# Sorted token rows gathered by a token list in place of scattered rows, and six of eight mixing batches moved behind the expert pairs

**Trace summary.** One profiled execution on the slowest core, in us unless ns is written; L12 is line 12 of the kernel. 1 busy time (PEld: TensorE's weight loads), 2 busy tenths in 40 slices (PEclk: granted clock), 3 DMA queues, 4 the chain that ended last, 5 costly groups with the idle time before them and its releaser, 6 DMA issues.

```text
span 686.8 us, 13205 instructions
## 1 busy us (share of the span) xinstructions
PE 592.4 (86%) x3695; PEld 461.5 (67%) x3695; DVE 409.6 (60%) x1516; ACT 433.9 (63%) x1199; POOL 316.2 (46%) x274
## 2 busy tenths in 40 slices
PE   2567499943899999979989999999999999999886
PEld 1556388831566877766776777777777777778665
DVE  7645365513687675867655655665556556654565
ACT  1745566622686777656866776767777767777452
POOL 3477700024888663337876333333323322335872
PEclk9999799985599999978989999999999999999898
DMA  9611223241011000001211000110001000000121
GB/s 329 252 51 46 74 70 88 74 140 46 17 31 28 21 1 2 1 1 62 68 38 36 7 18 14 32 32 16 17 28 28 24 18 24 28 12 21 51 74 47
DMA packets 33076, 33.75 MB, mean 49 GB/s; under 512 B 4512, under 2 KB 28992, under 8 KB 32240
## 3 DMA queue, kind: packets, MB, share of 16 engines
q1 hardware_dynamic: 28912, 24.52, 11.3%
q0 software_dynamic: 4096, 8.40, 4.2%
HBM read 19.85 MB, written 13.04 MB: 48 GB/s over the span
## 4 chain that ended last, share of the span: by engine, by line
PE 72%; DVE 14%; issue 6%; ACT 3%; POOL 2%; DMA 2%; SPq 0%; DVEq 0%; ACTq 0%; POOLq 0%
PE b_upB L1638 11%; PE b_last L1653 9%; PE b_upB L1625 5%; PE b_last L1521 5%; PE b_rest L1702 4%; PE b_rest L1496 4%; PE b_last L1341 3%; PE b_rest L1464 3%; PE b_upA L1341 3%; PE b_rest L1673 2%; PE b_upA L1572 2%; PE b_upA L1343 2%; PE b_upA L1342 2%; PE b_last L1343 2%; PE b_last L1342 2%
## 5 line engine op out<-in xcount | busy, mean ns | idle before, releaser
L524 POOL TENSOR_TENSOR rn<-ss,halves 128x8 f32<-128x8 f32 x64 | 108.2, 1691 | 227.9 <-DVE ss L1223 226.0
L797 ACT ACTIVATE prb<-prb,mneg 128x130 f32<-128x130 f32 (+1 forms) x256 | 115.1, 451 | 98.4 <-DVE mneg L1285 97.3
L1285 DVE CUSTOM_DVE_ANT_0 prb<-b_upB,bias 128x130 f32<-128x130 f32 (+1 forms) x256 | 84.2, 357 | 148.7 <-PE b_upB L1638 147.5
L1653 PEld LDWEIGHTS b_last<-v,prT 128*128 128x128 f32 x768 | 102.5, 196 | 9.8 <-DVE qs_all L1271 3.3
L1638 PE MATMUL b_upB<-qkT 64*128 64x258 f32 (+1 forms) x512 | 97.3, 385 | 11.1 <-DVE pnT L1295 10.8
L1653 PE MATMUL b_last<-v,prT 128*128 128x64 f32 x768 | 103.4, 272 | 0.7 <-DVE qs_all L1271 0.4
L473 POOL DMA_INDIRECT sorted_rows<-xf_all,pos x64 | 66.8, 1043 | 27.2 <-issue 17.2
L1638 PEld LDWEIGHTS b_upB<-qkT 64*128 64x128 f32 x512 | 49.2, 191 | 40.6 <-issue 23.2
L806 ACT ACTIVATE prT<-b_rest 128x512 f32<-128x512 f32 (+1 forms) x128 | 61.2, 478 | 5.7 <-PE b_rest L1702 5.0
L1702 PE MATMUL b_rest<-cst,prb 128*128 128x128 f32 x384 | 64.0, 276 | 0.0
L504 POOL DMA_INDIRECT taken<-expert_rows,pos x32 | 31.7, 990 | 69.9 <-DMA expert_rows<-moe_buf 61.3
(11 more groups left out here) (279 smaller groups left out, 1252.2 us busy)
## 6 DMA issues: line engine op xcount, KB each, us to landing
moe_buf<-sorted_rows SPq DMA_DIRECT2D x20, 128.0 KB, 2.5
expert_rows<-moe_buf SPq DMA_DIRECT2D x20, 128.0 KB, 1.8
moe_buf<-sorted_rows SPq DMA_DIRECT2D x39, 64.0 KB, 1.9
expert_rows<-moe_buf SPq DMA_DIRECT2D x39, 64.0 KB, 1.5
sorted_rows<-v SPq DMA_DIRECT2D x2, 1024.0 KB, 6.6
bias<-w_up SPq DMA_DIRECT2D x1, 2048.0 KB, 13.8
down<-w_dn SPq DMA_DIRECT2D x2, 1024.0 KB, 9.3
moe_buf<-w_up SPq DMA_DIRECT2D x4, 512.0 KB, 4.0
```

Of the source, the lines that this page charges most:

```text
L524: nc.gpsimd.tensor_tensor(rn[hs], ss[hs], halves[:], ALU.pow).then_inc(pool_root, 1)
L797: nc.scalar.activation(prb[k % 3][:, i, 0:n], prb[k % 3][:, i, 0:n], ACT.Exp, scale=-1.0, bias=mneg[:, qt, h:h + 1], accum_out=lsum[:, qt, ...
L1285: nc.vector.tensor_tensor_reduce(prb[k % 3][:, i, 0:n], b_sim[i][:, 0:n], bias[:, h, KEYS - n:KEYS], 1.0, FMAX, ALU.add, ALU.min, mneg[:, ...
L1653: ins = nc.tensor.matmul(b_pv[:, at:at + DH1], prT[k % 3][:, i, c * P:(c + 1) * P], v[:, c, h * DH1:(h + 1) * DH1], start=(k % 4 == 0 and ...
```

**Timings so far.**

| what | value |
|---|---|
| median time | 691.65 us |
| the profiled execution's own time, and its span | 688.57 us, 686.8 us |
| PE, DVE, ACT, POOL busy | 592.4, 409.6, 433.9, 316.2 us |
| first and last scatter of layer 0, mean of the 64 scatters | issue at 34.13 us, done at 76.55 us; 1.043 us |
| distance of two scatters in a row | 1.27 us (42.01 to 43.28 us) |
| last of eight mixing products (the one with the output weights) | 72.4 us |
| PE's 20 pairs | 82.8 to 146 us, 2.95 us each |
| granted clock, mean of the span | 0.938 |

**Task.**

```python
x = L0_attn_x                                   # (8, 256, 128)
xn = layernorm(x)
# layer 0 attention: 4 heads of 32, on its own layernorm of xn
q, k, v = split(xn2 @ w_qkv);  k = softmax(k, over tokens)
context = einsum('bnhd,bnhe->bhde', k, v);  out = (q * 32**-0.5) @ context @ w_out + b_out + xn
# layer 0 MoE: router on rms_norm(xn); for each token its two experts
up = xf @ w_up[id].T;  h = u * silu(gate);  down = h @ w_down[id].T;  sum of weights * down, + xn
x = x + attention + moe
xn = layernorm(x)
x = x + L1_attention(xn) + L1_moe(xn)           # 16 heads of 64, alibi, 2 null keys; grouped top 2 of 8
```

**Modification.** Layer by layer, the normal rows are stored in token order, without zeroing. From the row numbers DVE makes a lane (the low 7 bits) and a tile (the rest); for each of the 32 columns of tokens it compares lanes with 0 to 127, and PE multiplies that 128x128 table with a 128x40 table of token numbers, so that the sum over 32 matmuls lists the source token of each sorted row. GpSimd then gathers each sorted tile straight into SBUF (two gathers a pair in layer 0, one a tile in layer 1). Only batches 0 and 1 are mixed ahead of the pairs; batches 2 to 7 are mixed in 11 ticks behind the last pair, and `late_mixing` has no tick left for the attention steps. The splits of the attention weights, the alibi biases and the null values move into the pairs. The first expert tile of layer 1 moves from step 55 to step 47, and its weight splits from steps 38 to 47 to steps 20 to 29.

```diff
+EARLY = 2
...
-        sorted_rows = nc.dram_tensor("sorted_rows", (ROWS, D), F32, kind="Internal").ap()
+        normal_rows = [nc.dram_tensor(f"normal_rows{i}", (TILES * P, D), F32, kind="Internal").ap() for i in range(2)]
...
+        def mix_room(g):
+            return used_z if g < EARLY else used_v
+
+        def keT(g):
+            return mix_room(g)[:, g % 3 * S:(g % 3 + 1) * S]
...
+        def xaT_of(g):
+
+            return qkT[:, (B + g) * S:(B + g + 1) * S] if g < EARLY else prT_all[:, (g - EARLY) * S:(g - EARLY + 1) * S]
...
+        named = moe_buf[:, 0:2 * TILES * SLOTS].rearrange("p (c t) -> p c t", t=SLOTS)
...
-        mix_ring = [*turn_ring, b_pv, b_front]
+        mix_bank = [b_gate, b_up, b_gate, b_up, *b_sim, b_pv, b_y]
+        b_source = [b_prT[:, 64:64 + SLOTS], b_gate[:, 256:256 + SLOTS]]
...
-        TILE0 = 3 * STEPS + 7
+        TILE0 = 3 * STEPS - 1
...
-        SPLIT_AT = [38, 41, 44, 47]
+        SPLIT_AT = [20, 23, 26, 29]
         ROUTE0 = 2 * STEPS - 4
-        SCATTER0 = 2 * STEPS + 6
+        MIX_AHEAD, MIX_STEP = 11, -13
+        SOURCE0 = 2 * STEPS + 6
+        CHUNK = 4
+        CHUNKS = 2 * TILES // CHUNK
...
-            sp.wait_ge(zero_set, 1)
-            flat_rows = sorted_rows.rearrange("(p r) d -> p (r d)", p=P)
-            for at in range(0, ROWS * D // P, 2 * HD1):
-                n = min(2 * HD1, ROWS * D // P - at)
-                sp.dma_start(flat_rows[:, at:at + n], zeros[:, 0:n]).then_inc(zero_in, 16)
...
-            def load_rows(s):
-
-                if s >= 4:
-                    sp.wait_ge(pair_pe["turn"], s - 3)
-                sp.dma_start(rows_in[s % 4], sorted_rows[2 * s * P:2 * (s + 1) * P].rearrange("(t p) d -> p t d", p=P))\
-                    .then_inc(rows_loaded[s % 4], 16)
...
+            def keep_rows(layer, tiles):
+
+                sp.dma_start(normal_rows[layer].rearrange("(i p) d -> p i d", p=P)[:, tiles], xf_all[:, tiles]).then_inc(kept[layer], 16)
+
+            for h in range(2):
+                sp.wait_ge(xf_set, h + 1)
+                keep_rows(0, half_tiles(h))
+            for s in range(PAIRS):
...
+            for b in range(B):
+                sp.wait_ge(xn_set, b + 1)
+                keep_rows(1, slice(T * b, T * b + T))
...
-            def scatter(layer, c):
-
-                k, i = divmod(c, TILES)
-                nc.gpsimd.indirect_dma_start(out=sorted_rows, out_offset=bass.IndirectOffsetOnAxis(ap=pos[layer][:, k, i:i + 1], axis=0),
-                                             in_=xf_all[:, i], in_offset=None).then_inc(scattered[layer], 16)
-
-            pool.wait_ge(*ROUTED("pos"))
-            for c in range(2 * TILES):
-                scatter(0, c)
-
-            pool.wait_ge(scattered[0], 16 * 2 * TILES)
+            pool.wait_ge(acc_set, 1)
+            pool.wait_ge(small_in, 16)
+            for at in range(0, TILES, 4):
+                nc.gpsimd.tensor_tensor(acc_all[:, at:at + 4], acc_all[:, at:at + 4], b_out.unsqueeze(1).to_broadcast([P, 4, D]), ALU.add)\
+                    .then_inc(bias_added, 1)
...
+            def sorted_tile(layer, i, at, room, sem):
+
+                nc.gpsimd.indirect_dma_start(out=room, out_offset=None, in_=normal_rows[layer],
+                                             in_offset=bass.IndirectOffsetOnAxis(ap=source[layer][:, at:at + 1], axis=0)).then_inc(sem, 16)
+
+            def pair_rows(s):
+
+                if s >= 4:
+                    pool.wait_ge(pair_pe["turn"], s - 3)
+                for t in range(2):
+                    sorted_tile(0, s, 2 * s + t, rows_in[s % 4][:, t], rows_loaded[s % 4])
+
+            pool.wait_ge(kept[0], 32)
+            pool.wait_ge(*ROUTED("source"))
+            for s in range(4):
+                pair_rows(s)
...
+            for s in range(4, PAIRS):
+                pair_rows(s)
...
-            def scatters(s):
-
-                p = s - SCATTER0
-                if p == 0:
-                    pool.wait_ge(*ROUTED("pos", 1))
-                if 0 <= p < TILES:
-                    for c in range(2 * p, 2 * p + 2):
-                        scatter(1, c)
-                if p == TILES - 1:
-                    pool.wait_ge(scattered[1], 16 * 2 * TILES)
+            def tile_rows(s):
+
+                if s == SOURCE0 + 1:
+                    pool.wait_ge(*ROUTED("marked", 1))
+                    nc.gpsimd.tensor_tensor(named, named, token_names(), ALU.mult).then_inc(named_set, 1)
+                if s == SOURCE0 + 7:
+                    pool.wait_ge(kept[1], 16 * B)
+                    pool.wait_ge(*ROUTED("source", 1))
+                    for i in range(4):
+                        sorted_tile(1, i, i, tile_in[i % 4], rows_loaded[i % 4])
...
+                for i in tile_at(s, 1):
+                    if i + 4 < TILES1:
+                        pool.wait_ge(tile_pe["turn"], i + 1)
+                        sorted_tile(1, i + 4, i + 4, tile_in[i % 4], rows_loaded[i % 4])
...
+            for tick in range(EARLY + 5):
+                mixing(tick, range(EARLY))
+                if tick < 4:
+                    split_up(0, tick)
...
+                if s in (2, 4):
+                    split_qk(s // 2 - 1)
+                if s == 5:
+                    null_values()
+                if 6 <= s < 14:
+                    biases(range(2 * (s - 6), 2 * (s - 5)))
+            for tick in range(EARLY, EARLY + MIX_AHEAD):
+                mixing(tick, range(EARLY, B))
+
+            def late_mixing(s):
+                if MIX_STEP <= s < MIX_STEP + B + 5 - EARLY - MIX_AHEAD:
+                    mixing(EARLY + MIX_AHEAD + s - MIX_STEP, range(EARLY, B))
...
+            def where(layer):
+
+                f = routes[layer]
+                flat_pos = pos[layer][:].rearrange("p k i -> p (k i)")
+                dve.wait_ge(*ROUTED("pos", layer))
+                nc.vector.tensor_scalar(where_u[:, 0], flat_pos, P - 1, None, ALU.bitwise_and).then_inc(*f("lane"))
+                nc.vector.tensor_scalar(where_u[:, 1], flat_pos, 7, None, ALU.logical_shift_right).then_inc(*f("tile"))
+                dve.wait_ge(*ROUTED("tile", layer))
+                nc.vector.tensor_copy(where_f[:], where_u[:]).then_inc(*f("where"))
+
+            def mark_tiles(layer):
+
+                dve.wait_ge(*ROUTED("where", layer))
+                if layer:
+                    dve.wait_ge(up_lo[1], 4)
+                nc.vector.tensor_tensor(named, lanes[:, 0:SLOTS].unsqueeze(1).to_broadcast([P, 2 * TILES, SLOTS]),
+                                        where_f[:, 1].unsqueeze(2).to_broadcast([P, 2 * TILES, SLOTS]), ALU.is_equal).then_inc(*routes[layer]("marked"))
+
+            def lane_chunk(layer, q):
+
+                dve.wait_ge(*ROUTED("where", layer))
+                if q >= 2 or layer:
+                    dve.wait_ge(lanes_read, layer * CHUNKS + q - 1)
+                nc.vector.tensor_tensor(lane_room(q), lanes.unsqueeze(1).to_broadcast([P, CHUNK, P]),
+                                        where_f[:, 0, CHUNK * q:CHUNK * q + CHUNK].unsqueeze(2).to_broadcast([P, CHUNK, P]), ALU.is_equal)\
+                    .then_inc(lane_hit, 1)
+
+            def sources(layer):
+
+                dve.wait_ge(lanes_read, (layer + 1) * CHUNKS)
+                nc.vector.tensor_copy(source[layer][:], b_source[layer]).then_inc(*routes[layer]("source"))
...
+            where(0)
+            mark_tiles(0)
+            dve.wait_ge(*ROUTED("marked"))
+            nc.vector.tensor_tensor(named, named, token_names(), ALU.mult).then_inc(named_set, 1)
+            for q in range(CHUNKS):
+                lane_chunk(0, q)
+            sources(0)
...
+            for tick in range(EARLY + 5):
+                mixing(tick, range(EARLY))
+                if 1 <= tick < 5:
+                    split_up(0, tick - 1)
+            null_norms()
...
+                if s in (3, 5):
+                    split_qk(s // 2 - 1)
...
+            for tick in range(EARLY, EARLY + MIX_AHEAD):
+                mixing(tick, range(EARLY, B))
...
-                dve.wait_ge(bias_added, TILES // 4)
+                dve.wait_ge(mix_dve["add"], b + 1)
...
+                if s == SOURCE0:
+                    where(1)
+                if s == SOURCE0 + 1:
+                    mark_tiles(1)
+                for q in chunks_at(s):
+                    lane_chunk(1, q)
+                if s == SOURCE0 + 6:
+                    sources(1)
+                    slots(1)
+                    route1_part(15)
...
+                    if g == EARLY:
+                        pe.wait_ge(pair_dve["hid"], PAIRS)
+                        pe.wait_ge(pair_act["out"], PAIRS)
...
+            def sources(layer, q):
+
+                pe.wait_ge(lane_hit, layer * CHUNKS + q + 1)
+                if q == 0:
+                    pe.wait_ge(named_set, layer + 1)
+                for c in range(CHUNK):
+                    k = CHUNK * q + c
```

(106 more changed lines are left out.)

131 lines of the change are left out of this document (43 added, 88 removed).

**Effect.** Slower: a run takes 2.2% more time than it did.

| | before | after | ratio, 95% interval |
|---|---|---|---|
| first comparison, median of 10 executions each | 691.79 us | 717.32 us | 1.0222 (1.0177 to 1.0267) |
| second comparison, one chip, 13 and 4 executions | 694.25 us | 717.65 us | 1.0324 (1.0229 to 1.0419) |

The change makes the kernel slower, by 2.2 and 3.2% in the ratios and by 3.7 and 3.4% between the medians; 680 to 699 us was forecast. The ratios compare the fast executions of each kernel alone, in the first comparison 4 of the changed kernel's 10, and these are the ones in which TensorE's granted clock was highest (704.95 us at a mean of 0.947, 709.78 at 0.943, but 720.36 at 0.924).

What follows compares the result with a forecast made beforehand. Bounds: the first pair's wait for scatters, PE in the pairs, store, gathers and norm, then PE nine tenths busy. Terms -19 + 1.5 + 13 - 2 + 5 = -1.5, about -2.5 with x loads: 689 us, between 680 and 699.

Steps and rivals of the forecast that it cites:

- a large gain before the pairs: Before the first transposed pair: scatters and their loads leave the path, so it comes 19 us sooner.
- three losses: 1.5 us beside the pairs, 13 us in mixing behind them, 5 us in layer 1's matmuls.
- two small gains: 2 us from partly avoiding the 0.5 clock behind the pairs; x loads without zeroing stores move the sum from -1.5 to -2.5.
- Layer 1: In layer 1 the 32 list matmuls, 0.21 us each warm, come onto the full PE: 5 us lost.
- the earlier tiles change nothing: In layer 1, moving the expert tiles earlier was claimed to cost or gain nothing.
- The first pair: Start of layer 0's pairs: list ready near 47.5 us, about 14 us more DVE work, first pair near 62 us.
- The pairs: During the pairs: biases and splits fit mostly into idle time of ACT and DVE, 1.5 us lost.
- Two gathers a pair keep up: During the pairs: two gather issues cost POOL 2.5 us against a pair's 2.95 us, so they keep up.
- Mixing behind the pairs: Last pair to first attention transpose: 3.2 us a tick, 29 us against 16 before, 13 us lost.
- The clock behind the pairs: Behind the pairs PE stays busier, so the 0.5 clock after it is partly avoided: 2 us gained.
- The x loads without the zeroing stores: At the start: x loads no longer beside zeroing stores, taking the sum from -1.5 to about -2.5 us.

**Why the prediction was wrong.**

The forecast was 689 us, the sum of a large gain before the pairs, three losses and two small gains. The measured medians are 717.32 and 717.65 us, the ratios 1.0222 in one comparison and 1.0324 in the other. The main cause is layer 1's part of the change: with it alone put back the kernel took 697.02 us, beside 717.65 us for the changed kernel and 694.25 us for the kernel before on the same chip. By the ratios, 1.0058 (1.0026 to 1.0091) with layer 1 put back, that is three quarters of the loss in one comparison and four fifths in the other. Inside it the largest piece of work is the token list of layer 1, above all its 32 matmuls on TensorE. In attention steps 40 to 48, counted at full clock (length less half of the time at the half level, an estimate), the changed kernel took 36.7 us, without the matmuls 31.8, without DVE's lane tables too 30.0, and the kernel before 28.5. In the whole time the ratio was 1.0174 (1.0139 to 1.0210) without the matmuls and 1.0152 (1.0087 to 1.0218) without the tables too: clear of the second comparison's 1.0324 (1.0229 to 1.0419), not of the first's 1.0222 (1.0177 to 1.0267). So the size of that piece stays open, 0.5 or 1.5% for the matmuls; the changed kernel's own time moves with the clock it is granted.

**Layer 1, forecast 5 us lost, measured 20.6 us.** This is the step that failed most, and it is a term of the sum that was mis-sized for three reasons.
- The forecast priced the 32 matmuls at 0.21 us, 7 us in all, and let a part vanish in idle time. There was little: before, PE was busy for 12.85 us of the 14.0 us of attention steps 40 to 44, where the list is built. The 24 matmuls in them and their tables add 4.8 us at full clock, and the last eight, 1.91 us, come in the next steps. These 6.7 us are near the 5 that were forecast.
- It took the full clock for granted. In a profiled execution of the changed kernel the clock was granted at the half level from 338.7 to 355.8 us, right on the list, and the four steps took 27.2 us instead of 18.8. The trace of the kernel before has such stretches too, 6.8 us each at 295.0, 308.6 and 356.4 us, so the risk could be read there. Behind 190 us the changed kernel spent 65 and 77 us at the half level in two traces, with the matmuls out 52 and with the lane tables out too 45, with layer 1 back 39 (28 with its splits still early), and before 33. Counted as half lost, 65 us against 39 make about 13 of the 22.6 us by which these two profiled spans differ (715.7 and 693.1 us), and 65 us against 33 about 16 of the 28.9 us to the kernel before (686.8 us). One trace that has the matmuls spent only 41 us there, with six of the eleven mixing ticks moved to just ahead of the first attention step. So the lost clock is a large share of the cost in these traces; that the matmuls cause it is not shown.
- It left out the weight splits moved from steps 38 to 47 to steps 20 to 29, saying only that the earlier tiles change nothing. For the tiles that is nearly right: the first of them lies in steps 44 to 48, which were about 1.5 us longer at full clock even without the matmuls and the lane tables, and from step 48 to step 124 the distance to the kernel before moved by 1 us. But with the rest of layer 1 put back the early splits lengthened steps 20 to 32 from 42.3 to 46.1 us, with PE's work unchanged. What they cost in the whole time, about 3 us by the ratios (1.0102 against 1.0058), is within the intervals. With the list left out the kernel took 703.62 us, 6.6 us more than with layer 1 wholly back; what the early splits do not explain of that was not taken apart.

The window before the clock fell on the list, 331.9 to 338.7 us, and the half-clock window itself (columns: us, length, busy PE, PEld, DVE, ACT, POOL, granted clock, DMA share, GB/s):

```profile
331.90:338.70 6.80, 5.71 (x42) 4.29 (x40) 6.42 (x15) 4.09 (x13) 3.94 (x2) 1.00 0.00 1
```

```profile
338.70:355.80 17.10, 17.10 (x63) 13.71 (x63) 8.38 (x25) 5.13 (x13) 4.01 (x2) 0.50 0.01 1
```

PE was busy for 5.71 of 6.80 us before the clock fell, and then, by the trace's modelled ends, without a gap for 17.1 us at the 1.2 GHz level before it rose. The Trainium skill, "TensorE: Matmul & The Clock Gate", section "What's actually happening", says that the low level is the default and sustained activity lifts it. The two levels agree with this trace; that steady work soon lifts it does not hold for these 17.1 us, and the measurement decides.

**The first pair, forecast at 62 us, measured at 70.56 us (before: 81.08).** Nearly half of the expected 19 us was missed. The list was to be ready at 47.5 us, so its matmuls were to begin at 37.5; TensorE began them at 39.93 us and worked on them until 53.8 us, 13.86 us or 0.43 us each, against 10 us forecast. (The later list of layer 1 pays 0.24 us each at full clock. The forecast's own 0.21 us, doubled for the half level, would have given 13.4 us.) DVE's passes ahead of them were too low as well: two of 1,280 columns took 1.49 and 2.44 us, not 1.4 each, which is below even the 1.6 us that 1.28 us for 1,024 columns gives in proportion. The second and the first two lane tables ran beside GpSimd's bias additions (34.96 to 42.63 us); those two tables took 1.7 us each, and the same pass 0.69 us later, when GpSimd had ended. That this is the reason was not tested. Slots, shares, splits and two batches of mixing then took 16.8 us instead of 14.

**The pairs, forecast 1.5 us longer, measured 1.3 us.** Before, it is 65.2 us from the first transpose to the store behind the last pair (81.08 to 146.25); after, 66.5 us to the first late mixing matmul (70.56 to 137.01), which waits for the same last copy. Two gathers a pair keep up, and biases and splits mostly hide in ACT and DVE; about 1 us of the 1.3 is one break in the rhythm of 2.95 us a pair, between 91.7 and 95.6 us, where ScalarE works on the null values. This step was right.

**Mixing behind the pairs, forecast 13 us lost, measured about 16.** From the first late product at 137.01 us to the first attention transpose at 169.23 us it is 32.2 us, of which the ticks are 26 at 3.62 us each; forecast were 29 us and 3.2 us a tick. Before, store, gathers, sums and norm took 15.9 us. The store and the gathers now hide below the mixing, but the first sum stands behind all eleven ticks although it needs batch 0 alone.

**The clock behind the pairs, forecast 2 us gained, measured nothing.** It still fell to one half, at 167.8 us instead of 148.2, and for 27 us instead of 41; from the first attention transpose to the first score matmul it is 19.3 us after and 19.2 us before.

**The x loads without the zeroing stores, forecast about 1 us gained, measured nothing.** The first x load took 4.35 us instead of 3.96, and the sums that give the row numbers began at 32.87 us instead of 32.46.

So at the first score matmul the changed kernel was 6.2 to 7.1 us late where the forecast had it 6.5 us early. With layer 1 put back the whole time was only 2.8 us above the kernel before by the medians, 0.58% (0.26 to 0.91) by the ratio: layer 0's part is a small loss where a gain was forecast, and not the main one.

**What to carry to other kernels.**

Work that is moved off an idle engine onto the one that bounds the stage has to be priced with nearly its full duration, and once more at the half clock if the stage's traces show stretches of it. A token list made by matmuls took scatters off a path where TensorE idled and brought the first pair 10.5 us forward; the same list in a stage where TensorE was busy 92% of the time bought no time that a trace shows and cost 6.7 us at full clock, more where the clock was at one half. Where one change is made in two stages, price and test them apart: here undoing the second half alone gave back 20.6 us.

**What the runs showed of the hardware.**

- Layer 0's list matmuls took 0.43 us each from 39.93 us on, and layer 1's the same matmuls 0.24 us at full clock, although the windows give 1.00 for the clock from 34 to 51 us: the first clock record of that trace is at 62.0 us, so a window ahead of it says nothing of the clock. Their price is near the 0.445 us of the half level.
- The same 8 float32 list matmuls took 1.91 us at the full clock and 3.56 us at the half one, and TensorE stayed at the half level for 17.1 us in which the trace has it busy throughout.
- DVE's 512-column table pass took 1.7 us beside GpSimd's additions and 0.69 us without them, in the same trace.
- The same kernel was measured from 704.95 to 724.48 us; in the first comparison 704.95 us went with a mean clock of 0.947 and 720.36 us with 0.924. Differences of a few us between kernels so near to TensorE's limit need the clock of each trace beside them.
- When the half level comes differs between traces of nearly the same work: steps 40 to 44, at about 330 to 360 us, ran at a mean clock of 0.69 in the changed kernel and at 0.92 in one that differs only in six mixing ticks placed before 185 us. Whether the move did it, one trace of each does not show.
